# Attention scores and maxima as 64-row matmuls: one head in each half of TensorE's rows

## The chip, the cores and the metric

The program runs on one core of one Trainium2 chip. The metric is device time in microseconds, the median of several executions. The engines have short names in the profile: PE is TensorE (PEld its weight loads), DVE is VectorE, ACT is ScalarE, POOL is GpSimd and SP is SyncE. Each works through its own instructions in order and waits on semaphores for the others.

## What is computed

A stack of four blocks, each added to its input after a layer norm: causal attention with 16 heads of 8 channels, a mixture of 8 experts, causal attention with ALiBi biases, and a mixture of 14 experts. The input is 16 sequences of 512 tokens with 128 channels, all fp32. The parts that matter here are the two attentions:

```
q, k = ...                                   # (16, 16 heads, 512, 8)
scores = einsum('bhqd,bhkd->bhqk', q, k) * scale      # layer 1 adds -slope * distance
scores = where(causal, scores, -inf)
attn = softmax(scores, axis=-1)
out = einsum('bhqk,bhkd->bqhd', attn, v)
x = x + layernorm(out @ Wo)
```

## The kernel before, in words

**Stacks.** q and k are split into three bf16 terms each, and six products of terms, 8 channels each, stand below one another: 48 rows. Rows for the ALiBi bias and for the query's negated maximum follow. A head takes 64 rows, so two heads share the 128 partitions: heads of half 0 on rows 0 to 63, heads of half 1 on rows 64 to 127. `q_stack` holds both heads of a pair at once, in three buffers for three batches. `k_stack` holds every pair twice, `[P, NB, 2, PAIRS, T]`: with half 0 the rows 64 to 127 are zero, with half 1 the rows 0 to 63. A matmul over all 128 rows then gives the scores of one head alone. The zeros are set once per layer by two DVE memsets (L572, L573), for which SP waits (`rows_set`) before it loads a stack.

**The sweep.** `attention_tensor`, `attention_vector` and so on each run the same body for every batch, in 16 slots. At any time one batch has its scores and weighted sums, the next one its maxima, the one after that its projections, and older ones their output and routing.

**Scores.** `scores(slot, half_of_quad)` is called twice a slot, 32 times a batch. A call fills two PSUM banks of `s_ps`, one for each half, with keys on the partitions and 512, 384, 256 or 128 queries in the columns. Each bank begins with a matmul that adds the causal mask to its first 128 columns (L175) and goes on with the scores (L177). ScalarE takes both banks in one exponential (L374). `weigh` multiplies the result with v as four matmuls of 32 columns of the array each (L193).

**Maxima.** Softmax needs each query's maximum first. `max_group(ph, g)` computes scores the other way round, queries on the partitions, for 4, 2 or 1 heads: a mask matmul (L210), then one per head (L215), into one of two banks of `m_ps`. DVE reduces the bank (L466) and frees it. PE waits until group g - 2 has been reduced. There are 44 groups a batch. `max_schedule` spreads them over the slots, between the score groups.

**Helpers.** Transposes and projections of other batches (`heads_turned` L235, `project_x` L243, `project_q` L256, `finish_y` L294, the routing's L1102 to L1145 and others) stand between, all in the bank `misc`.

**What sets the order.** It is the order of the code on each engine. The stacks go through DRAM: POOL and DVE split q and k (L546, L626, L632, L637), SP writes the parts (L724) and loads the stacks (L765, L766) once the previous scores are done.

Of the kernel before, what the change touches and what calls it, by code (L numbers as in the profile page):

```python
# [4 lines left out]
F32 = mybir.dt.float32  # L5
# [7 lines left out]
P = 128  # L13
# [12 lines left out]

MAX_GROUPS = [(qt, h0, n) for qt, n in ((0, 4), (1, 2), (2, 1), (3, 1)) for h0 in range(0, 8, n)]
MG = len(MAX_GROUPS)
# [20 lines left out]
class Attention:  # L49
# [9 lines left out]
    def __init__(self, stack, ctx, nc, x_sb):  # L59
        def sb(name, shape, dt=F32):  # L60
            return stack.enter_context(nc.sbuf_tensor(name, shape, dt))

        def sem(name):
# [4 lines left out]
        self.q_stack = sb("q_stack", [P, NB, PAIRS, T], BF16)  # L68
        self.k_stack = sb("k_stack", [P, NB, 2, PAIRS, T], BF16)

# [37 lines left out]
            "y_full y_ready y_stats y_var y_rstd y_normed".split())  # L108
        (self.x_ready, self.xn_eps, self.y_eps, self.v_zeroed, self.v_set, self.rows_set, self.rows_written) = (sem(name) for name in
            "x_ready xn_eps y_eps v_zeroed v_set rows_set rows_written".split())  # L110

# [28 lines left out]
def attention_tensor(pe, nc, A, W, R, Q=None):  # L140
# [6 lines left out]
    def body(n, turn):  # L147
# [14 lines left out]
        def scores(slot, half_of_quad):  # L162

            j, kt = divmod(slot, TT)
            pair, g = 2 * j + half_of_quad, 2 * slot + half_of_quad
            if slot == 0 and half_of_quad == 0:
                pe.wait_ge(A.max_loaded, 64 * now + 32)
            if slot == SLOTS // 2 and half_of_quad == 0:
                pe.wait_ge(A.max_loaded, 64 * now + 64)
            if begun(GROUPS * now + g - 1):  # L170
                pe.wait_ge(A.probs_ready, GROUPS * now + g - 1)
            for half in range(2):
                bank = W.s_ps[:, 2 * (g % 2) + half, :]

                mm(bank[:, 0:P], W.causal[:, :], W.ident16[:, :], start=True, stop=False,  # L175
                   skip_group_check=True)
                last = mm(bank[:, 0:T - kt * P],  # L177
                          A.k_stack[:, cur, half, pair, kt * P:(kt + 1) * P],
                          A.q_stack[:, cur, pair, kt * P:T], start=False, stop=True, skip_group_check=True)
            last.then_inc(A.scores_full, 1)  # L180
# [18 lines left out]
        def max_group(ph, g):  # L199
# [5 lines left out]
            if begun(count - 1):  # L205
# [3 lines left out]

            mm(bank[:, :, keys - P:keys], W.ident16[:, :],  # L210
               W.causal[:, :].unsqueeze(1).to_broadcast([P, heads, P]), start=True, stop=False,
               skip_group_check=True)
            for h in range(h0, h0 + heads):
                half, pair = h // 4, 4 * ph + h % 4
                last = mm(bank[:, h - h0, :], A.q_stack[:, nxt, pair, qt * P:(qt + 1) * P],  # L215
                          A.k_stack[:, nxt, half, pair, 0:keys], start=False,
                          stop=(h == h0 + heads - 1), skip_group_check=True)
# [232 lines left out]
def attention_vector(dve, nc, A, W, R, Q=None):  # L450
# [5 lines left out]
    def body(n, turn):  # L456
# [60 lines left out]
        for slot in range(SLOTS):  # L517
# [51 lines left out]

            if slot == 1 and isinstance(n, int) and n == -2:  # L570

                v.memset(A.k_stack[64:P, :, 0, :, :].bitcast(F32), 0.0)  # L572
                v.memset(A.k_stack[0:64, :, 1, :, :].bitcast(F32), 0.0).then_inc(A.rows_set, 1)  # L573
            if slot == 2 and has(n - 2):
# [113 lines left out]
def attention_sync(sp, nc, A, W, R, Q, X):  # L688
# [4 lines left out]
    def body(n, turn):  # L693
# [61 lines left out]
        if has(n + 2):  # L755
            sp.wait_ge(A.parts_written, 2 * WRITES * (now + 3))
            sp.sem_inc(W.passed, 1)
            if begun(GROUPS * now):
                sp.wait_ge(A.scores_full, GROUPS * now)
                sp.sem_inc(W.passed, 1)  # L760
            if isinstance(n, int) and n == -2:
                sp.wait_ge(A.rows_set, layer + 1)
            for half in range(2):
                rows = slice(64 * half, 64 * half + 64)
                sp.dma_start(A.q_stack[rows, new, :, :], W.stack_dram[0, :, half]).then_inc(A.stack_loaded, 16)  # L765
                sp.dma_start(A.k_stack[rows, new, half, :, :], W.stack_dram[1, :, half]).then_inc(A.stack_loaded, 16)  # L766

# [818 lines left out]
def sandwich(nc, x, consts, weights, out):  # L1586

    with ExitStack() as ctx:
# [11 lines left out]
        def constant(name, ap, rows=None):  # L1600
# [7 lines left out]
        x_sb = sb(ctx, "x", [P, TILES, C])  # L1608
        (W.ident, W.ident16, W.causal, W.before, W.ones16, W.ones32) = (constant(name, consts[name]) for name in
            "ident ident16 causal before ones16 ones32".split())  # L1610
        (W.zeros, W.upto, W.partition, W.numbers, W.regions, W.minus_half) = (constant(name, consts[name]) for name in
# [28 lines left out]
        constants_loaded, x_first, x_rest, stored = (sem(s) for s in ("constants_loaded", "x_first", "x_rest", "stored"))  # L1640
        W.passed = sem("passed")
        all_loaded = (constants_loaded, 16 * len(loads))
        bufs = routing_buffers(ctx, nc)
# [61 lines left out]
        def _(pe):  # L1705
            pe.wait_ge(*all_loaded)
            for layer in range(2):
                attention_tensor(pe, nc, A, W, R[layer])
# [15 lines left out]
        def _(dve):  # L1724
            dve.wait_ge(*all_loaded)
            R[1].kept = bufs["kept"]
            for layer in range(2):
# [128 lines left out]
```

## Time and profile before

| What | Value |
|---|---|
| Median of 3 executions | 2878.29 us (2874.03 to 2881.54) |
| Span of the profiled execution, first to last instruction | 2908.9 us |
| Mean granted TensorE clock over the span | 0.897 |
| PE matmul busy | 2058.9 us, 71% |
| DVE busy | 1942.3 us, 67% |
| ACT busy | 1283.7 us, 44% |
| POOL busy | 1256.3 us, 43% |

The profiled execution is one of its own, told here by its span; it lies 1.1% above the median of the timed ones. Busy shares are means over very different stages: attention of layer 0 runs from about 60 to 1050 us and that of layer 1 from about 1480 to 2420, with tables, experts and the final sums in between and behind. A PE matmul's duration in the profile includes its way through the array, so neighbouring matmuls overlap in the records; what a matmul costs in a stream is read from start to start.

### The profile page before, as it was taken

Reading aid. Unit: us, or ns where it says so; the run is one execution under the profiler, and the core shown is the slowest. Engines: PE = TensorE matmul, PEld = TensorE weight load, DVE = VectorE, ACT = ScalarE, POOL = GpSimd, SP = SyncE. Lnnn points to the kernel's source line nnn. Section 1 sums busy time; section 2 is a strip of 40 time slices with the busy share of each in tenths; the row PEclk is TensorE's granted clock in tenths of the full one; section 3 lists DMA queues with packets and bytes.
Section 4 is the critical chain, followed back from the end, with each engine's and each line's share of the span. In section 5 each row is a group of like instructions: output and inputs, shape, how many; then the busy total and the mean of one; then the engine's idle time right before and its main releaser. Section 6 shows DMA issues by size and latency. Waiting matters only on the chain.

```text
span 2908.9 us, 64066 instructions
## 1 busy us (share of the span) xinstructions
PE 2058.9 (71%) x17502; PEld 1322.7 (45%) x17686; DVE 1942.3 (67%) x6008; ACT 1283.7 (44%) x2474; POOL 1256.3 (43%) x1461
## 2 busy tenths in 40 slices
PE   2898888888878842999538887878788884488100
PEld 1444444444444422999414444444444442477100
DVE  3778877787888753444467788878888864444355
ACT  0455444455445521777305544444444453366100
POOL 1114444444454355333443344445445324422676
PEclk9899999999999965999769999999999996699555
DMA  5322233222223031222242343333423223233232
GB/s 142 87 71 68 76 85 83 65 64 65 79 78 97 15 87 35 70 69 69 68 117 73 92 104 80 83 89 92 107 78 83 82 56 96 68 96 96 82 87 79
DMA packets 232110, 233.67 MB, mean 80 GB/s; under 512 B 30668, under 2 KB 211852, under 8 KB 223596
## 3 DMA queue, kind: packets, MB, share of 16 engines
q1 hardware_dynamic: 172608, 176.55, 22.7%
q0 software_dynamic: 17088, 35.03, 4.3%
q10 hardware_dynamic: 42156, 18.91, 2.3%
q8 instruction: 130, 2.13, 0.3%
q14 instruction: 128, 1.05, 0.1%
HBM read 128.02 MB, written 103.42 MB: 80 GB/s over the span
## 4 chain that ended last, share of the span: by engine, by line
PE 34%; DVE 25%; issue 18%; POOL 9%; DMA 5%; ACTq 3%; ACT 3%; SPq 1%; DVEq 1%; another core or an unknown queue 0%; POOLq 0%
DVE neg_max L466 9%; PE m_ps L215 5%; PE s_ps L1343 4%; PE m_ps L1353 4%; PE o_ps L193 4%; POOL last_got_sb L1193 4%; DMA k_stack<-stack_dram 4%; PE s_ps L177 4%; PE m_ps L210 3%; PE s_ps L175 2%; DVE route_shared L905 2%; ACTq L1390 2%; PE misc L235 2%; DVE route_stats L894 1%; DVE stats L500 1%
## 5 line engine op out<-in xcount | busy, mean ns | idle before, releaser
L466 DVE TENSOR_REDUCE neg_max<-m_ps 128x1 f32<-128x384 f32 (+3 forms) x1408 | 856.4, 635 | 270.1 <-PE m_ps L215 234.9
L374 ACT ACTIVATE probs<-s_ps 128x1024 f32<-128x1024 f32 (+3 forms) x1024 | 692.8, 703 | 629.4 <-PE s_ps L177 575.3
L210 PE MATMUL m_ps<-causal_sb,ident_sb 128*128 128x128 bf16 (+2 forms) x1408 | 359.9, 256 | 297.7 <-DVE neg_max L466 213.7
L215 PE MATMUL m_ps<-k_stack,q_stack 128*128 128x128 bf16 (+3 forms) x1984 | 502.3, 310 | 0.0
L177 PE MATMUL s_ps<-q_stack,k_stack 128*128 128x384 bf16 (+3 forms) x1928 | 482.0, 302 | 0.0
L175 PE MATMUL s_ps<-ident_sb,causal_sb 128*128 128x128 bf16 x2048 | 415.9, 224 | 21.8 <-issue 13.8
L193 PE MATMUL o_ps<-probs,v_aug 128*32 128x512 f32 (+3 forms) x4096 | 388.2, 450 | 3.8 <-issue 2.0
L210 PEld LDWEIGHTS m_ps<-causal_sb,ident_sb 128*128 128x128 bf16 x1408 | 139.6, 99 | 460.2 <-DVE neg_max L466 358.7
L1180 POOL DMA_INDIRECT sorted_in<-route_rows,route_row x256 | 258.1, 1008 | 121.1 <-issue 64.4
L1375 ACT ACTIVATE x_hidden<-s_ps,x_tile_tail 128x128 f32<-128x128 f32 x828 | 244.4, 367 | 100.0 <-PE s_ps L1343 66.5
L1439 POOL COPY x_tile_w<-x_w 128x512 f32 (+1 forms) x278 | 151.9, 547 | 305.9 <-PE s_ps L1343 305.9
L1343 PE MATMUL s_ps<-x_rows_t,x_tile_w 128*128 128x128 f32 x1656 | 239.8, 282 | 30.8 <-ACT x_hidden L1375 22.8
L177 PEld LDWEIGHTS s_ps<-q_stack,k_stack 128*128 128x128 bf16 x2048 | 204.8, 100 | 103.6 <-issue 21.8
L175 PEld LDWEIGHTS s_ps<-ident_sb,causal_sb 128*128 128x128 bf16 x2048 | 201.9, 101 | 89.9 <-issue 59.1
L215 PEld LDWEIGHTS m_ps<-k_stack,q_stack 128*128 128x128 bf16 x2048 | 198.0, 102 | 75.1 <-issue 11.0
L1343 PEld LDWEIGHTS s_ps<-x_rows_t,x_tile_w 128*128 128x128 f32 x1656 | 210.4, 194 | 45.5 <-POOL x_tile_w L1439 36.0
L1353 PE MATMUL m_ps<-x_tile_tail,x_hidden 128*128 128x128 f32 x1656 | 230.8, 276 | 0.3 <-DVE x_out L1421 0.3
L1353 PEld LDWEIGHTS m_ps<-x_tile_tail,x_hidden 128*128 128x128 f32 x1656 | 208.0, 193 | 0.5 <-issue 0.5
L617 POOL TENSOR_SCALAR rstd<-mean_var 128x4 f32<-128x4 f32 x64 | 14.6, 228 | 446.3 <-DVE mean_var L505 445.8
L1421 DVE TENSOR_TENSOR x_out<-m_ps,x_tile_tail 128x128 f32<-128x128 f32 x278 | 80.7, 290 | 163.7 <-PE m_ps L1353 163.1
L1065 POOL TENSOR_SCALAR route_rstd<-route_mean_var 128x4 f32<-128x4 f32 x64 | 14.7, 230 | 355.8 <-DVE route_mean_var L899 355.8
L1193 POOL DMA_INDIRECT route_shared<-sorted_out,route_got_row x128 | 133.5, 1043 | 42.2 <-issue 41.3
(173 smaller groups left out, 3112.1 us busy)
## 6 DMA issues: line engine op xcount, KB each, us to landing
q_stack<-stack_dram SPq DMA_DIRECT2D x64, 512.0 KB
k_stack<-stack_dram SPq DMA_DIRECT2D x64, 512.0 KB
stack_dram<-part SPq DMA_DIRECT2D x64, 384.0 KB
x_rows<-sorted_in SPq DMA_DIRECT2D x278, 64.0 KB, 1.8
sorted_out<-x_out ACTq DMA_DIRECT2D x278, 64.0 KB, 1.6
stack_dram<-part SPq DMA_DIRECT2D x64, 256.0 KB
stack_dram<-part SPq DMA_DIRECT2D x64, 128.0 KB
kept_dram<-route_shared SPq DMA_DIRECT2D x16, 256.0 KB, 2.3
```

Source lines behind the costliest of these rows:

```text
L175: mm(bank[:, 0:P], W.causal[:, :], W.ident16[:, :], start=True, stop=False, skip_group_check=True)
L177: last = mm(bank[:, 0:T - kt * P], A.k_stack[:, cur, half, pair, kt * P:(kt + 1) * P], A.q_stack[:, cur, pair, kt * P:T], start=False, sto ...
L193: last = mm(W.o_ps[32 * c:32 * c + 32, kt * P:T], A.v_aug[:, buf, kt, 4 * j + c, :], A.probs[:, g % 4, half, 0:T - kt * P], start=(kt == 0 ...
L210: mm(bank[:, :, keys - P:keys], W.ident16[:, :], W.causal[:, :].unsqueeze(1).to_broadcast([P, heads, P]), start=True, stop=False, skip_gro ...
L215: last = mm(bank[:, h - h0, :], A.q_stack[:, nxt, pair, qt * P:(qt + 1) * P], A.k_stack[:, nxt, half, pair, 0:keys], start=False, stop=(h ...
L374: do(A.probs[:, g % 4, :, 0:T - kt * P], W.s_ps[:, 2 * (g % 2):2 * (g % 2) + 2, 0:T - kt * P], ACT.Exp, scale=SCALE).then_inc(A.probs_read ...
L466: v.tensor_reduce(A.neg_max[:, ph, qt, h0:h0 + heads], W.m_ps[:, g % 2, 0:heads * (qt + 1) * P].rearrange("p (h k) -> p h k", h=heads), AX ...
L1180: pool.indirect_dma_start(W.sorted_in, bass.IndirectOffsetOnAxis(ap=R.row[:, turn, t, j:j + 1], axis=0), R.rows[:, turn, t, :], None).then ...
L1193: pool.indirect_dma_start(R.got[buf][:, t, j, :], None, W.sorted_out[0:R.slots * P, :], bass.IndirectOffsetOnAxis(ap=R.got_row[:, turn, t, ...
L1343: last = mm(W.s_ps[:, i, f * P:(f + 1) * P], X.tile_w1[:, i, f * P:(f + 1) * P], X.rows_t[:, i, :], start=True, stop=True)
L1353: last = mm(W.m_ps[:, i, 0:C], X.hidden[:, (k - 1) % 4, f * P:(f + 1) * P], X.tile_tail[:, (k - 1) % 4, f * C:(f + 1) * C], start=(f == 0) ...
L1375: last = nc.scalar.activation(X.hidden[:, (k + 1) % 4, f * P:(f + 1) * P], W.s_ps[:, i, f * P:(f + 1) * P], func, bias=X.tile_tail[:, (k + ...
```

## The change

Scores, maxima and masks become matmuls over 64 rows. `k_stack` loses the dimension with the zero halves, and the memsets and the semaphore `rows_set` with it. A head's scores use rows 0 to 63 or rows 64 to 127 of the array only. The two halves of a score group are issued alternately: the mask of both, then the scores of both.

A mask of 128 keys against an identity doesn't fit 64 rows, so it comes in two parts of 64 columns. `later_keys` is the old constant, loaded twice, once for each half of the partitions. `earlier_queries` is its counterpart for the maxima, made on DVE by five instructions at the start, for which PE waits (`masks_made`). `MAX_GROUPS` is ordered so that groups alternate between the halves; numbers and sizes are the same.

```diff
-MAX_GROUPS = [(qt, h0, n) for qt, n in ((0, 4), (1, 2), (2, 1), (3, 1)) for h0 in range(0, 8, n)]
+MAX_GROUPS = [(qt, h0 + 4 * half, n) for qt, n in ((0, 4), (1, 2), (2, 1), (3, 1)) for h0 in range(0, 4, n)
+              for half in range(2)]
...
-        self.k_stack = sb("k_stack", [P, NB, 2, PAIRS, T], BF16)
+        self.k_stack = sb("k_stack", [P, NB, PAIRS, T], BF16)
...
+            banks = [W.s_ps[:, 2 * (g % 2) + half, :] for half in range(2)]
+            for part in range(2):
+                for half in range(2):
+                    rows = slice(64 * half, 64 * half + 64)
+                    mm(banks[half][:, 64 * part:64 * part + 64], W.later_keys[rows, part, :], W.ident16[rows, rows],
+                       start=part == 0, stop=False, skip_group_check=True)
             for half in range(2):
-                bank = W.s_ps[:, 2 * (g % 2) + half, :]
-
-                mm(bank[:, 0:P], W.causal[:, :], W.ident16[:, :], start=True, stop=False,
-                   skip_group_check=True)
-                last = mm(bank[:, 0:T - kt * P],
-                          A.k_stack[:, cur, half, pair, kt * P:(kt + 1) * P],
-                          A.q_stack[:, cur, pair, kt * P:T], start=False, stop=True, skip_group_check=True)
+                rows = slice(64 * half, 64 * half + 64)
+                last = mm(banks[half][:, 0:T - kt * P],
+                          A.k_stack[rows, cur, pair, kt * P:(kt + 1) * P],
+                          A.q_stack[rows, cur, pair, kt * P:T], start=False, stop=True, skip_group_check=True)
             last.then_inc(A.scores_full, 1)
...
-            mm(bank[:, :, keys - P:keys], W.ident16[:, :],
-               W.causal[:, :].unsqueeze(1).to_broadcast([P, heads, P]), start=True, stop=False,
-               skip_group_check=True)
+            rows = slice(64 * (h0 // 4), 64 * (h0 // 4) + 64)
+            for part in range(2):
+                at = keys - P + 64 * part
+                mm(bank[:, :, at:at + 64], W.earlier_queries[rows, part, :],
+                   W.ident16[rows, rows].unsqueeze(1).to_broadcast([64, heads, 64]), start=part == 0, stop=False,
+                   skip_group_check=True)
             for h in range(h0, h0 + heads):
-                half, pair = h // 4, 4 * ph + h % 4
-                last = mm(bank[:, h - h0, :], A.q_stack[:, nxt, pair, qt * P:(qt + 1) * P],
-                          A.k_stack[:, nxt, half, pair, 0:keys], start=False,
+                pair = 4 * ph + h % 4
+                last = mm(bank[:, h - h0, :], A.q_stack[rows, nxt, pair, qt * P:(qt + 1) * P],
+                          A.k_stack[rows, nxt, pair, 0:keys], start=False,
                           stop=(h == h0 + heads - 1), skip_group_check=True)
...
-            if slot == 1 and isinstance(n, int) and n == -2:
-
-                v.memset(A.k_stack[64:P, :, 0, :, :].bitcast(F32), 0.0)
-                v.memset(A.k_stack[0:64, :, 1, :, :].bitcast(F32), 0.0).then_inc(A.rows_set, 1)
...
-            if isinstance(n, int) and n == -2:
-                sp.wait_ge(A.rows_set, layer + 1)
...
-                sp.dma_start(A.k_stack[rows, new, half, :, :], W.stack_dram[1, :, half]).then_inc(A.stack_loaded, 16)
+                sp.dma_start(A.k_stack[rows, new, :, :], W.stack_dram[1, :, half]).then_inc(A.stack_loaded, 16)
...
+            for half in range(2):
+                rows = slice(64 * half, 64 * half + 64)
+                for part in range(2):
+                    last = nc.vector.tensor_scalar(W.earlier_marks[rows, part, :], W.numbers[rows, 0:P], W.partition[rows, 0:1],
+                                                   float(64 * (part - half)), ALU.subtract, ALU.is_lt)
+            last.then_inc(marks_made, 1)
+            dve.wait_ge(marks_made, 1)
+            nc.vector.tensor_scalar(W.earlier_queries[:, :, :], W.earlier_marks[:, :, :], NEG, None,
+                                    ALU.mult).then_inc(masks_made, 1)
```

On TensorE, in slot 6 of a batch in layer 0's steady loop, one score group, a maximum group, the weighted sum and a helper (`heads_turned`) follow each other. Before:

```order
L171 REGISTER_ALU
L175 MATMUL s_ps<-ident_sb,causal_sb 128x128
L177 MATMUL s_ps<-q_stack,k_stack 128x256
L175 MATMUL s_ps<-ident_sb,causal_sb 128x128
L177 MATMUL s_ps<-q_stack,k_stack 128x256
L206 REGISTER_ALU
L210 MATMUL m_ps<-causal_sb,ident_sb 128x128
L215 MATMUL m_ps<-k_stack,q_stack 128x512
L193 MATMUL o_ps<-probs,v_aug 32x384 x4
L235 MATMUL misc<-ident_sb,quad 128x128 x4
```

And in the changed kernel, at the same place:

```order
L172 REGISTER_ALU
L177 MATMUL s_ps<-ident_sb,later_keys_sb 128x64 x4
L181 MATMUL s_ps<-q_stack,k_stack 128x256 x2
L210 REGISTER_ALU
L217 MATMUL m_ps<-ident_sb,earlier_queries_sb 128x64 x2
L222 MATMUL m_ps<-k_stack,q_stack 128x512
L197 MATMUL o_ps<-probs,v_aug 32x384 x4
L242 MATMUL misc<-ident_sb,quad 128x128 x4
```

The score group has six matmuls in place of four, with its two scores side by side, and the maximum group has two masks in place of one. Nothing else moved.

On DVE, at the very start of the program, before:

```order
L1723 UNCONDITIONAL_BRANCH
L600 MEMSET route_seen 128x7
L500 BN_STATS stats<-x_sb 128x6 x4
L505 BN_AGGR mean_var<-stats 128x2 x4
L510 TENSOR_SCALAR xn<-x_sb,mean_var,rstd 128x128 x4
L572 MEMSET k_stack 64x3x2048
L573 MEMSET k_stack 64x3x2048
L546 CAST part<-rest 128x512 x2
```

And in the changed kernel:

```order
L1731 UNCONDITIONAL_BRANCH
L1737 TENSOR_SCALAR earlier_marks_sb<-numbers_sb,partition_sb 64x128 x4
L1741 TENSOR_SCALAR earlier_queries_sb<-earlier_marks_sb 128x256
L603 MEMSET route_seen 128x7
L507 BN_STATS stats<-x_sb 128x6 x4
L512 BN_AGGR mean_var<-stats 128x2 x4
L517 TENSOR_SCALAR xn<-x_sb,mean_var,rstd 128x128 x4
L553 CAST part<-rest 128x512 x2
```

Five instructions for the masks come ahead of the first statistics, and the two memsets ahead of the casts are gone.

## Rows read from the trace of the kernel before

**Rows 1.** The page: busy time of each engine, and the granted clock in 40 slices.
```profile
PE 2058.9 (71%) x17502; PEld 1322.7 (45%) x17686; DVE 1942.3 (67%) x6008; ACT 1283.7 (44%) x2474; POOL 1256.3 (43%) x1461
...
PEclk9899999999999965999769999999999996699555
```

**Rows 2.** Windows: seven batches of layer 0, eight of layer 1, one 3.4 us stretch.
```profile
core 0: us, PE busy (x) PEld busy (x) DVE busy (x) ACT busy (x) POOL busy (x), PEclk, DMA share, GB/s
453.80:895.00 441.20, 357.28 (x3090) 202.04 (x3129) 356.16 (x1072) 218.63 (x337) 204.24 (x217) 0.98 0.28 74
1697.00:2178.10 481.10, 384.98 (x3420) 220.14 (x3466) 392.10 (x1210) 228.62 (x369) 226.39 (x248) 0.98 0.34 91
571.40:574.80 3.40, 3.40 (x24) 1.71 (x22) 2.36 (x7) 0.77 (x2) 0.00 (x0) 0.50 0.03 5
```

**Rows 3.** The chain's shares by line, layer 0's window, then layer 1's.
```profile
by line: issue 16.9%; DVE neg_max L466 13.2%; PE m_ps L215 8.1%; PE o_ps L193 6.4%; PE s_ps L177 5.3%; PE m_ps L210 4.7%; DVE route_shared L905 4.6%; PE s_ps L175 3.4%; PE misc L235 2.9%; DVE route_stats L894 2.5%; DVE stats L500 2.5%; DVE 
...
by line: issue 18.0%; DVE neg_max L466 14.5%; PE m_ps L215 6.9%; DMA k_stack<-stack_dram 4.7%; PE o_ps L193 4.6%; PE s_ps L177 4.5%; PE m_ps L210 4.2%; PE s_ps L175 2.2%; DVE max_rest L479 2.1%; DVE route_shared L1216 2.1%; PE misc L294 1.9
```

**Rows 4.** Waits of DVE (us in total, times, longest), layer 0's window, then layer 1's.
```profile
DVE neg_max L466 <- PE m_ps L215: 48.1, 45, 3.5
DVE recip L492 <- PE misc L235: 12.1, 16, 0.9
...
DVE neg_max L466 <- PE m_ps L215: 43.9, 54, 2.2
DVE recip L492 <- PE misc L235: 8.9, 11, 0.9
```

**Rows 5.** Timeline of PE (start us, duration us): score groups of 128 and 512 columns.
```profile
556.54 0.22 PE L175 MATMUL s_ps<-ident_sb,causal_sb 128*128 128x128 bf16 x1
556.59 0.22 PE L177 MATMUL s_ps<-q_stack,k_stack 128*128 128x128 bf16 x1
...
556.76 0.22 PE L210 MATMUL m_ps<-causal_sb,ident_sb 128*128 128x128 bf16 x1
...
589.37 0.22 PE L175 MATMUL s_ps<-ident_sb,causal_sb 128*128 128x128 bf16 x1
...
589.91 0.22 PE L210 MATMUL m_ps<-causal_sb,ident_sb 128*128 128x128 bf16 x1
```

**Rows 6.** Timeline of PE: small matmuls, each with weights of its own.
```profile
603.12 0.22 PE L1143 MATMUL misc<-route_chosen,ones_sb 128*128 128x24 bf16 x3
603.20 0.18 PE L1145 MATMUL misc<-route_seen,ones_sb 128*128 128x32 bf16 x1
```

**Rows 7.** Timeline of PE: a 64-row helper, L193's column groups, full-array helpers.
```profile
558.15 0.33 PE L215 MATMUL m_ps<-k_stack,q_stack 128*128 128x384 bf16 x1
558.41 1.16 PE L274 MATMUL misc<-wku_sb,gelu 64*128 64x128 f32 x8
...
580.65 1.06 PE L193 MATMUL o_ps<-probs,v_aug 128*32 128x512 f32 x8
...
584.53 0.33 PE L215 MATMUL m_ps<-k_stack,q_stack 128*128 128x384 bf16 x1
584.70 0.60 PE L243 MATMUL misc<-ident_sb,xn 128*128 128x128 f32 x4
...
591.68 1.02 PE L256 MATMUL misc<-xn_t,wq_sb 128*128 128x512 f32 x2
```

**Rows 8.** Timeline around the memsets: start of layer 0, then of layer 1.
```profile
34.39 5.18 DVE L573 MEMSET k_stack<- 64x6144 f32 x1 [1.32 <-issue]
...
36.18 1.15 POOL L632 TENSOR_TENSOR rest<-full,part 128x512 f32<-128x512 f32 x1
...
39.50 0.35 DVE L546 CAST part<-rest 128x512 bf16<-128x512 f32 x1
...
1458.74 0.35 DVE L546 CAST part<-rest 128x512 bf16<-128x512 f32 x1
...
1461.20 1.17 POOL L637 TENSOR_TENSOR part<-rest,part 128x512 bf16<-128x512 f32 x1
...
1491.30 1.11 DVE L510 TENSOR_SCALAR xn<-x_sb,mean_var,rstd 128x128 f32<-128x128 f32 x4
```

More of the change, by code:

```diff
@@ L108, in __init__ @@
             "y_full y_ready y_stats y_var y_rstd y_normed".split())
-        (self.x_ready, self.xn_eps, self.y_eps, self.v_zeroed, self.v_set, self.rows_set, self.rows_written) = (sem(name) for name in
-            "x_ready xn_eps y_eps v_zeroed v_set rows_set rows_written".split())
+        (self.x_ready, self.xn_eps, self.y_eps, self.v_zeroed, self.v_set, self.rows_written) = (sem(name) for name in
+            "x_ready xn_eps y_eps v_zeroed v_set rows_written".split())
 def max_schedule():
@@ L1608, in sandwich @@
         x_sb = sb(ctx, "x", [P, TILES, C])
-        (W.ident, W.ident16, W.causal, W.before, W.ones16, W.ones32) = (constant(name, consts[name]) for name in
-            "ident ident16 causal before ones16 ones32".split())
+        (W.ident, W.ident16, W.before, W.ones16, W.ones32) = (constant(name, consts[name]) for name in
+            "ident ident16 before ones16 ones32".split())
+        W.later_keys = sb(ctx, "later_keys", [P, 2, P], BF16)
+        for half in range(2):
+            loads.append((W.later_keys[64 * half:64 * half + 64, :, :], consts["causal"].rearrange("(s r) k -> r s k", s=2)))
+        W.earlier_queries = sb(ctx, "earlier_queries", [P, 2, P], BF16)
+        W.earlier_marks = sb(ctx, "earlier_marks", [P, 2, P])
         (W.zeros, W.upto, W.partition, W.numbers, W.regions, W.minus_half) = (constant(name, consts[name]) for name in
@@ L1641, in sandwich @@
         W.passed = sem("passed")
+        marks_made, masks_made = sem("marks_made"), sem("masks_made")
         all_loaded = (constants_loaded, 16 * len(loads))
@@ L1706, in _ @@
             pe.wait_ge(*all_loaded)
+            pe.wait_ge(masks_made, 1)
             for layer in range(2):
@@ L1725, in _ @@
             dve.wait_ge(*all_loaded)
+            for half in range(2):
+                rows = slice(64 * half, 64 * half + 64)
[6 more added lines that the diff above has]
+                                    ALU.mult).then_inc(masks_made, 1)
             R[1].kept = bufs["kept"]
```

## The prediction

> **What bounds the kernel now.** I read the page first. [rows 1] shows PE busy for 71% of the span and DVE for 67%, neither of them full, and the granted TensorE clock at nine tenths or more in nearly all slices of the two attention stages. So no engine alone is the bound, and a share of busy time does not say what a faster score is worth. I then cut two stretches out of the steady attention loops, each from one L510 instruction to the same one some batches later: seven batches of layer 0 and eight of layer 1 [rows 2]. A batch takes 441.2 / 7 = 63.0 us and 481.1 / 8 = 60.1 us. In both, DVE is busy for 81%. The chain of waits over the same stretches [rows 3] alternates between "DVE neg_max" and PE's own lines, with about a sixth of "issue", mostly small gaps between dependent DVE instructions. This is a ring of two engines that work in order: PE makes a maximum group, DVE reduces it, PE may be two groups ahead at most. The waits [rows 4] give the ceiling for anything done to PE: DVE waits for PE 48.1 + 12.1 us in seven batches, 8.6 us a batch, and 43.9 + 8.9 us in eight, 6.6 us a batch. No saving on PE can take more than about 16 x (8.6 + 6.6) = 243 us.
>
> What the change touches directly is the score groups, lines L175 and L177. They hold 5.3 + 3.4 = 8.7% of the chain in layer 0, which is 5.5 us a batch, and 4.5 + 2.2 = 6.7% in layer 1, 4.0 us a batch [rows 3].
>
> **The score group, step by step.** Today it is mask, score, mask, score, strictly one after another. Start to start, the rows of [rows 5] give 0.05 to 0.06 us for a 128-column mask, and 0.22 us for the whole group at 128 columns and 0.54 at 512. That is 0.11 us of masks and twice the columns of one score; at the mean of the four sizes (320 columns) it is 0.38 us. There are 32 groups a batch, 12.2 us.
>
> Afterwards there are four masks of 64 columns and two scores, alternating between rows 0 to 63 and rows 64 to 127. If the two row groups work at once, a score pair costs the columns of one score, 0.136 us at the mean. For the masks, two bounds: pairs at once cost 2 x 0.028 = 0.06 us; one after another 4 x 0.028 = 0.11. The small matmuls of [rows 6], each with its own 128-column weights, start every 0.025 us or so, so 0.028 is no faster than what the engine already does. Add the stagger between partners: 7 ns by the column groups below, or 0.025 at most. The group then takes 0.20 to 0.27 us instead of 0.38, a saving of 48% down to 30%. I take 41%, nearer to full overlap, because of the next row.
>
> No row shows two row groups at once. The nearest are the column groups of [rows 7]: the eight 512-column fp32 matmuls of L193, four 32-column groups in two rounds, take 1.06 us together, while two such matmuls of L256 on the whole array take 1.02. Four run in the time of one. So this array does overlap matmuls in disjoint parts of it; that it also does so for rows is my assumption. The Trainium skill (TensorE: Matmul & The Clock Gate, "Part 3: Packing small matmuls — row/col tiling") says matmuls in different row groups run concurrently too, four of them 3.07 times as fast; no row here shows it, and the number isn't used below.
>
> At 41%, the chain loses 0.41 x 5.5 = 2.3 us a batch in layer 0 and 0.41 x 4.0 = 1.6 in layer 1: 16 x 3.9 = **63 us**. The bounds give 46 and 73.
>
> **What it adds on PE: changes of array shape.** [rows 7] has the pair that matters. L215 with 384 columns is followed 0.17 us later by a full-array matmul (L243), and 0.26 us later by the 64-row L274. The difference of 0.09 us is the price of going between the whole array and 64 rows. Now scores and maxima, most of what PE does, are 64-row, and every full-array helper between them pays on both sides. In layer 0, thirteen helpers a batch are full-array (L235 four times, L243, L256, L284, L294, L1102, L1111, L1119, L1128, L1141 with what follows it). Five come right behind a weigh group (L193, 32 columns), where a change of shape existed, and add one; eight add two: 21. L263 and L274, already 64-row, save 1 and 2, so 18 net. Layer 1 has the same number of full-array helpers (L265 and L276 for L1102 and L1111), six behind a weigh, and nothing to save: 20. At 0.093 us this is 1.7 and 1.9 us of PE a batch. Of the chain, PE's lines in [rows 3] are some 31% and 25%, with the smaller lines that the row cuts off about 35%; so 0.6 us a batch, 32 batches, **+20 us**. If all of it lay on the chain it would be 32 x 1.8 = 57 us.
> The Trainium skill (TensorEngine Tiling (Array Packing), "Key Properties") says that changing the tiling mode, not just the tile, drains TensorE. That speaks against this change, and the trace agrees, with 0.09 us for it; the page has no price.
>
> **Maxima.** A group's heads all lie in one half, so nothing inside it overlaps: two masks of 64 columns per head replace one of 128, about 0.056 us either way. Only two neighbouring groups in opposite halves can overlap, four times a batch, at most 0.2 us each, and there PE often waits for DVE anyway. Bounds 0 and 9 us gained on the chain; I take 3. The new order of the groups changes which heads, not sizes.
>
> **Start.** Layer 0: the two DVE memsets of 5.18 us go [rows 8]. The second held back the cast at 39.50; its input was there at 36.18 + 1.15 = 37.33, so 2.2 us. In return five mask instructions stand ahead of DVE's first work and PE's: 1.11 us for four full tensor_scalars, so 1.0 to 1.5. Layer 1: the cast at 1458.74 waited likewise, but POOL took up its result only at 1461.20, behind gathers, so 0 to 5 us. Together **-2 us**. One more constant is loaded beside 33, hidden by the others. Key stack transfers keep bytes and order.
>
> **What takes part of it back.** Saved 2 us a batch on PE brings DVE forward, and DVE with its busy time and gaps fills most of a batch; paths through it that are now slightly shorter take over. And where PE waits, its clock may fall: [rows 2] has a 3.4 us stretch at clock 0.50 (1.2 GHz), with PE busy all through it by the records and doing half the work. A clock of 0.98 over 441 us is 4% at the lower level, five such stretches in seven batches. A few more of them cost up to 1.7 us of PE each, a third of it on the chain. For both I take back a third of the net: **+15 us**. Bounds are 0 and all of it.
>
> **Sum.** -63 + 20 - 3 - 2 + 15 = -33 us. The profiled execution's span, 2908.9 us, lies 1% over the median of the timed runs, 2878.3; a 1% scale changes a term of 33 us by 0.3. So 2876 us for a profile like this one, and **2845 us** for the median, 1.2% faster.
>
> **Rivals.**
> A, the forecast: overlap happens and part of it reaches the end. From -73 + 16 (little on the chain from shape changes) - 9 - 5, about -70, up to -46 + 25 + 12, about -9: 2808 to 2869 us. Chance 0.68.
> B, overlap happens and DVE or the clock takes all of it. For it: DVE at 81%, and its issue gaps on top. Against: 8.6 and 6.6 us a batch of DVE waiting for PE. Its clock form: one more 3.4 us stretch per batch costs 1.7 x 0.4 = 0.7 us, 22 us in all. It gives 2867 to 2887, middle 2877. Chance 0.17.
> C, the other side: the row groups do not work at once. The score pair then costs both scores' columns, masks 4 x 0.028 = 0.11 us as before, saving nothing, while the shape changes stay: +20 - 2 = +18, 2896 us, up to +55, 2933, if most of them lie on the chain. The point from which this mechanism decides: the overlap must save more than the 0.6 us a batch that the changes of shape cost on the chain, of 5.5 and 4.0 us of scores there, so some 13% of a score group. Against C is the fourfold overlap of L193 alone. Chance 0.15, the case in which the change doesn't do what it says.
>
> **Range and chances.** A measurement of this kernel can tell about 0.3%, 9 us. A reaches faster almost wholly, B is same with a little on either side, C is slower. Faster 0.70, same 0.14, slower 0.16. The range 2808 to 2885 holds A and most of B and leaves out C, the lower tail of A and the rest.
>
> **What the profile after would show.** Overlap: the two scores of a group start within 0.03 us of each other instead of 0.11 to 0.27; a 512-column group takes 0.28 to 0.35 us, not 0.54. Shape changes: 0.09 us more between a 64-row group and each full-array helper. Path: L175's and L177's successors fall from 8.7% and 6.7% of the chain to 5 and 4. DVE waits for maxima shrink from 6.9 to about 5 us a batch, and PE's for DVE grow. Start: the first maximum about 1 us earlier. I am wrong if score partners don't overlap, if a 64-row matmul is slower to start or load than the rows above, or if the granted clock spends clearly more than 4% of the loops at its lower level.

## The result, and the profile after

The changed kernel takes 2981.99 us (median of 4, 2957.68 to 2996.44) against 2879.91 us: ratio 1.0351, 95% interval 1.0302 to 1.0400. I had forecast 2845 us and a range of 2808 to 2885, so the sign is wrong, and the time lies above the top even of rival C. The profile below is of the longest of these executions, 2996.44 us.

Matmuls and loop structure did what the prediction said. The next fence is the timeline of PE in the changed kernel (start us, duration us), one score group of 384 columns between a helper (L291) and a maximum group (L217, L222).

```profile
420.44 0.66 PE L291 MATMUL misc<-ident_sb,heads_out 128*128 128x128 f32 x4 [0.26 <-ACT full L404]
421.03 0.23 PE L177 MATMUL s_ps<-ident_sb,later_keys_sb 64*128 64x64 bf16 x4
421.10 0.33 PE L181 MATMUL s_ps<-q_stack,k_stack 64*128 64x384 bf16 x2
421.26 0.22 PE L217 MATMUL m_ps<-ident_sb,earlier_queries_sb 64*128 64x64 bf16 x4
421.32 0.38 PE L222 MATMUL m_ps<-k_stack,q_stack 64*128 64x512 bf16 x2
421.63 1.07 PE L197 MATMUL o_ps<-probs,v_aug 128*32 128x512 f32 x8
```

The two scores take 0.33 us together, which is the duration of one, and four masks take 0.23. From the group's start to the next group it is 0.23 us; the upper bound of the prediction gave 0.30 for this size, and one after another it would be 0.44. So the row groups overlap fully here. In the next rows two maximum groups of opposite halves overlap as well.

The page shows what did not hold. These are its lines on busy time, the clock and the chain.

```profile
span 2994.2 us, 71164 instructions
...
PE 2092.2 (70%) x21142; PEld 1272.1 (42%) x21142; DVE 1917.9 (64%) x6009; ACT 1278.9 (43%) x2474; POOL 1246.2 (42%) x1461
...
PEclk9998778797779775899857888888887878699655
...
PE 37%; DVE 23%; issue 14%; POOL 10%; DMA 6%; ACT 3%; ACTq 3%; SPq 2%; DVEq 1%; POOLq 0%
```

Against [rows 1], the nines of the clock in the attention stages have become sevens and eights, and the share of PE in the chain has risen to 37%, though each score group is shorter. In the kernel before it was 34%:

```profile
PE 34%; DVE 25%; issue 18%; POOL 9%; DMA 5%; ACTq 3%; ACT 3%; SPq 1%; DVEq 1%; another core or an unknown queue 0%; POOLq 0%
```

The windows below are cut as in [rows 2]: seven batches of layer 0, eight of layer 1, and one stretch at the lower level.

```profile
core 0: us, PE busy (x) PEld busy (x) DVE busy (x) ACT busy (x) POOL busy (x), PEclk, DMA share, GB/s
476.20:940.80 464.60, 368.65 (x3895) 194.66 (x3889) 356.77 (x1073) 219.22 (x337) 203.45 (x217) 0.83 0.26 70
1746.90:2256.20 509.30, 395.56 (x4328) 205.99 (x4325) 391.03 (x1210) 226.26 (x369) 225.97 (x248) 0.82 0.32 86
848.40:868.90 20.50, 19.11 (x146) 10.45 (x148) 10.72 (x27) 6.83 (x11) 10.97 (x11) 0.50 0.63 156
```

A batch takes 66.4 and 63.7 us, 3.3 and 3.5 more than before. The granted clock fell from 0.98 to 0.83 and 0.82: of its two levels, 2.4 and 1.2 GHz, the lower holds for 34 to 35% of the time instead of about 5%. It comes more often and lasts longer: in the two windows of the kernel before, 13 stretches are at the lower level and each rises again after 3.4 us; here there are 44, and in the longest PE works at half speed for 20.5 us while it is busy 93% of them. DVE's waits for PE, the ceiling of [rows 4], grew instead of shrinking. Layer 0's window, then layer 1's:

```profile
DVE neg_max L473 <- PE m_ps L222: 59.5, 66, 3.9
DVE recip L499 <- PE misc L242: 21.5, 20, 2.2
...
DVE neg_max L473 <- PE m_ps L222: 64.8, 80, 2.4
DVE recip L499 <- PE misc L242: 24.2, 16, 2.2
```

That is 11.6 us a batch instead of 8.6, and 11.1 instead of 6.6. PE's own waits at L217 for DVE grew too, as forecast: from 47.2 to 69.6 us in layer 0's window and from 68.6 to 85.9 in layer 1's. So the changed kernel does have more pauses on PE, which is where theory 1 below starts.

### The profile page after: what moved, and what is told of

Its sections match the earlier page's. It is cut to its first block, busy times and chain, and to the rows that moved or that the text cites. A ratio compares the mean times of both kernels' runs of the same rounds, so it can differ in the third digit from the quotient of the medians.

```text
span 2994.2 us, 71164 instructions
## 1 busy us (share of the span) xinstructions
PE 2092.2 (70%) x21142; PEld 1272.1 (42%) x21142; DVE 1917.9 (64%) x6009; ACT 1278.9 (43%) x2474; POOL 1246.2 (42%) x1461
## 3 DMA queue, kind: packets, MB, share of 16 engines
q14 instruction: 128, 1.05, 0.1%
## 4 chain that ended last, share of the span: by engine, by line
PE 37%; DVE 23%; issue 14%; POOL 10%; DMA 6%; ACT 3%; ACTq 3%; SPq 2%; DVEq 1%; POOLq 0%
DVE neg_max L473 8%; PE o_ps L197 7%; PE s_ps L1344 4%; PE m_ps L1354 4%; PE m_ps L222 4%; DMA k_stack<-stack_dram 4%; POOL last_got_sb L1194 4%; PE m_ps L217 3%; PE misc L242 2%; PE s_ps L181 2%; PE misc L301 2%; DVE route_shared L906 2%; PE s_ps L177 2%; ACTq L1391 1%; DVE route_stats L895 1%
## 5 line engine op out<-in xcount | busy, mean ns | idle before, releaser
L217 PE MATMUL m_ps<-ident_sb,earlier_queries_sb 64*128 64x64 bf16 (+2 forms) x2816 | 376.9, 227 | 368.7 <-DVE neg_max L473 291.4
L222 PE MATMUL m_ps<-k_stack,q_stack 64*128 64x128 bf16 (+3 forms) x2048 | 533.8, 352 | 0.0
L217 PEld LDWEIGHTS m_ps<-ident_sb,earlier_queries_sb 64*128 64x128 bf16 x2816 | 227.5, 104 | 608.2 <-DVE neg_max L473 470.3
L197 PE MATMUL o_ps<-probs,v_aug 128*32 128x512 f32 (+3 forms) x4096 | 456.9, 522 | 1.5 <-issue 0.9
L181 PE MATMUL s_ps<-q_stack,k_stack 64*128 64x512 bf16 (+3 forms) x2048 | 442.1, 338 | 0.0
L177 PE MATMUL s_ps<-ident_sb,later_keys_sb 64*128 64x64 bf16 x4096 | 352.4, 205 | 21.5 <-issue 17.4
L177 PEld LDWEIGHTS s_ps<-ident_sb,later_keys_sb 64*128 64x128 bf16 x4096 | 213.8, 99 | 193.5 <-issue 131.8
L222 PEld LDWEIGHTS m_ps<-k_stack,q_stack 64*128 64x128 bf16 x2048 | 203.0, 111 | 8.2
L181 PEld LDWEIGHTS s_ps<-q_stack,k_stack 64*128 64x128 bf16 x2048 | 153.3, 102 | 0.0
L1194 POOL DMA_INDIRECT last_got_sb<-sorted_out,route_got_row x128 | 128.4, 1003 | 45.6 <-issue 39.1
```

What stands on the lines that cost most here:

```text
L177: mm(banks[half][:, 64 * part:64 * part + 64], W.later_keys[rows, part, :], W.ident16[rows, rows], start=part == 0, stop=False, skip_group ...
L181: last = mm(banks[half][:, 0:T - kt * P], A.k_stack[rows, cur, pair, kt * P:(kt + 1) * P], A.q_stack[rows, cur, pair, kt * P:T], start=Fal ...
L197: last = mm(W.o_ps[32 * c:32 * c + 32, kt * P:T], A.v_aug[:, buf, kt, 4 * j + c, :], A.probs[:, g % 4, half, 0:T - kt * P], start=(kt == 0 ...
L217: mm(bank[:, :, at:at + 64], W.earlier_queries[rows, part, :], W.ident16[rows, rows].unsqueeze(1).to_broadcast([64, heads, 64]), start=par ...
L222: last = mm(bank[:, h - h0, :], A.q_stack[rows, nxt, pair, qt * P:(qt + 1) * P], A.k_stack[rows, nxt, pair, 0:keys], start=False, stop=(h ...
L1194: pool.indirect_dma_start(R.got[buf][:, t, j, :], None, W.sorted_out[0:R.slots * P, :], bass.IndirectOffsetOnAxis(ap=R.got_row[:, turn, t, ...
```

## Experiments

Two theories of the lower clock. **Theory 1:** overlapping shortens PE's work, the pauses grow, and the clock falls in them. **Theory 2:** a 64-row matmul with nothing beside it lets the clock fall however busy PE is. A third question is what the changes of array shape cost. In each pair of clock values below the first is layer 0's window, the second layer 1's.

### No overlap, still 64 rows

```diff
-                    rows = slice(64 * half, 64 * half + 64)
+                    rows = slice(0, 64)
```
in the masks, the scores and the maxima. Half of the heads are computed from the other half's rows.

> The changed kernel, but both heads of a pair are computed from rows 0 to 63, so no two matmuls can overlap; heads of half 1 get half 0's scores, so the output is not the reference's. Theory 1 (the clock falls because overlapping leaves TensorE with pauses): a batch's scores take 12 us of PE again as in the kernel before, the pauses fill up, the granted clock in the loops returns to 0.95 or more, and the time comes near the kernel before plus the shape changes, 2885 to 2920 us. Theory 2 (64-row matmuls let the clock fall whether they overlap or not): the clock in the loops stays at 0.83 or below although PE is busier, and with the overlap gone the time is above the changed kernel's, 3020 to 3100 us.

Measured: 3223.55 us (3144.14 to 3271.08). The executions scatter by 4%; the shortest is 9% above the kernel before, and its mean clock over the span, 0.79, is still below the 0.81 to 0.83 of the changed kernel. The two windows are from an execution of 3227.76 us.

```profile
493.00:1023.40 530.40, 501.76 (x3887) 266.05 (x3886) 358.31 (x1072) 225.26 (x337) 203.93 (x217) 0.71 0.23 62
1860.30:2437.80 577.50, 528.45 (x4330) 272.82 (x4329) 387.95 (x1210) 235.94 (x368) 226.12 (x248) 0.73 0.28 76
```

PE is busy for 95% of layer 0's window, more than in any other kernel here, and has the lowest clock, 0.71. (A part of that busy time is a result of the low clock, at which matmuls take longer.) So pauses are not what keeps the clock low, and theory 1 falls in its simple form. They are where it starts to be low, though. The next fence shows the longest stretch at the lower level and the 3.4 us ahead of it:

```profile
517.40:623.10 105.70, 104.42 (x623) 53.37 (x623) 59.31 (x172) 36.23 (x52) 32.37 (x35) 0.50 0.18 48
513.90:517.30 3.40, 1.78 (x16) 1.36 (x13) 3.03 (x11) 1.02 (x1) 1.61 (x2) 1.00 0.68 231
```

PE had paused, the clock fell, and then it stayed at 0.50 for 106 us with PE busy for 99% of them. PE had paused ahead of every other fall as well, in the windows of this run, of the kernel before and of the changed kernel, and in those shown below of the run with partners, its control and the two runs with one part of the change. What differs is what follows: in the kernel before the clock is back after 3.4 us each time, with 64 rows and nothing beside them often not. So what holds of theory 2 is that such matmuls keep the clock low however busy PE is; the fall itself still follows a pause. The time is above theory 2's range, in the shortest execution too; why the loss is so large I did not take apart.

### More work for PE

Behind each `weigh` but a quad's last, `rep` = 4 or 2:

```diff
+            if kt < TT - 1:
+                for _ in range(rep):
+                    for c in range(4):
+                        mm(W.o_ps[32 * c:32 * c + 32, 0:2 * P], W.zeros[:, 0:16].bitcast(BF16),
+                           W.zeros[:, :].bitcast(BF16), start=False, stop=False, skip_group_check=True)
```

> The changed kernel, and behind every weighted sum but a quad's last 16 more matmuls of 256 columns with zero weights, four column groups at once, that add zeros to the same bank: 0.43 us of whole-array work at the full clock, 12 times a batch, mostly where PE would wait for DVE. If the lower clock is what costs, it returns to 0.92 or more in the loops and the kernel gets faster by being given more work, 2880 to 2940 us. If the clock is only a companion and the cause is shape changes or order, the added 5 us a batch cost up to a third on the chain: 3000 to 3040 us.

Measured: 2953.37 us, ratio 1.0231 (1.0201 to 1.0261), so 29 us less than the changed kernel with 5 us a batch of useless work added.

```profile
458.20:902.20 444.00, 362.54 (x5234) 210.54 (x5229) 350.47 (x1073) 216.23 (x337) 202.93 (x217) 0.93 0.28 74
1709.50:2222.10 512.60, 432.48 (x5873) 245.57 (x5868) 383.37 (x1209) 226.17 (x369) 225.62 (x248) 0.84 0.32 86
```

In layer 0 the clock rose to 0.93 and a batch takes 63.4 us, 2.9 less than in the changed kernel. In layer 1 it stayed at 0.84 and a batch takes 64.1, 0.4 more. The time follows the clock layer by layer. It missed the range I gave, 2880 to 2940; layer 1 gained nothing.

> The kernel before with the same 16 matmuls. Its clock is 0.98 in the loops, so there is little to win: up to 8 us from the clock, against 0 to 57 us of work on the chain. 2875 to 2930 us. Beside the run before this one it gives the price of the added work where the clock is already full.

Measured: 2919.80 us, ratio 1.0129 (1.0111 to 1.0147). Where the clock is at 0.97 to 0.99 anyway, the same work costs 38 us. If it costs the same in the changed kernel, it gave back about 38 + 29 = 67 us there before its own price; this is an estimate.

> Half of the added work of the run with 16 (8 matmuls, 0.21 us). If the clock is the cause, the time lies between the changed kernel and that run, 2920 to 2960 us, with a clock between 0.83 and that run's. If not, 2985 to 3015 us.

Measured: 2977.01 us, ratio 1.0327 (1.0310 to 1.0344), clock 0.83 and 0.84. Half the work raised the clock hardly at all and gained 5 us, within the scatter of the changed kernel. My expectation of half the effect missed.

### Partners for the maxima

The groups of one half now precede those of the other, and beside a group, in the other 64 rows, a matmul with zero weights adds zeros to the bank of the weighted sums. This is done where ScalarE can't be reading that bank, for 23 of the 44 groups.

```diff
+            if beside:
+                mm(W.o_ps[:, 0:heads * P], zeros, A.k_stack[other, nxt, 4 * ph, 0:heads * P], start=False, stop=False,
+                   skip_group_check=True)
...
+                if beside:
+                    mm(W.o_ps[:, 0:keys], zeros, A.k_stack[other, nxt, pair, 0:keys], start=False, stop=False,
+                       skip_group_check=True)
                 last = mm(bank[:, h - h0, :], A.q_stack[rows, nxt, pair, qt * P:(qt + 1) * P],
```

> The changed kernel, with a partner for the maxima: beside most maximum matmuls, in the other 64 rows, runs a matmul of the same columns with zero weights into the bank of the weighted sums, which adds zeros. The groups of one half come before those of the other, so that partners never meet. It costs the issue only, since partners overlap. Theory 2 (64 rows alone let the clock fall): the clock in the loops rises from 0.83 to 0.92 or more with hardly any PE time added, and the time falls to 2840 to 2920 us; at the full clock the overlap of the scores was to give 2845. If only the amount of PE time matters, the clock stays near 0.83 and the time at 2980 or above.

> Control of the run before: the changed kernel with that order of the maximum groups and no partners. Both theories: within 0.5% of the changed kernel, 2970 to 2995 us, clock 0.83 in the loops; a little slower, since neighbouring groups of opposite halves no longer overlap.

Measured: 2925.24 us with partners, ratio 1.0146 (1.0124 to 1.0167), and 2998.14 us for the control with the same order and none, ratio 1.0383 (1.0366 to 1.0400). The control lies 3 us above its range, and the partners give 73 us. Here is a group with them in the timeline of PE, then the two windows of this run, then those of the control.

```profile
606.05 0.22 PE L223 MATMUL m_ps<-ident_sb,earlier_queries_sb 64*128 64x64 bf16 x2
606.10 0.38 PE L229 MATMUL o_ps<-k_stack,zeros_sb 64*128 64x512 bf16 x1
606.10 0.38 PE L231 MATMUL m_ps<-k_stack,q_stack 64*128 64x512 bf16 x1
...
459.30:900.40 441.10, 352.99 (x4246) 184.56 (x4244) 357.33 (x1072) 216.90 (x337) 203.54 (x217) 0.92 0.28 74
1695.10:2185.70 490.60, 398.32 (x4739) 203.35 (x4736) 382.71 (x1210) 226.68 (x369) 225.79 (x248) 0.88 0.34 89
```

```profile
481.80:963.00 481.20, 398.73 (x3892) 205.58 (x3890) 359.49 (x1073) 219.87 (x337) 203.44 (x217) 0.81 0.26 68
1774.60:2271.20 496.60, 408.34 (x4330) 206.79 (x4328) 380.59 (x1209) 226.77 (x369) 225.57 (x248) 0.85 0.33 88
```

In the group shown the partner starts with the group's matmul and takes no time from it. Real results, their order and the shape changes are the same in both kernels; only the other 64 rows work or rest. The clock rises from 0.81 to 0.92 and from 0.85 to 0.88. The falls are nearly as many, 31 stretches at the lower level in the two windows against 33 in the control, but they last 190 us in all instead of 333, the longest 13.7 instead of 37.5. This is the cleanest evidence for theory 2: with the other 64 rows at work the clock comes back sooner. The time missed my range by 5 us.

> The run with partners, with partners also in slot 0 and no added work: two more of 44 groups. Theory 2: clock a little higher, 0.89 to 0.93, time 2910 to 2930 us, at or just below the run with partners.

Measured: 2921.09 us (2910.68 to 2934.60), ratio 1.0114 (1.0093 to 1.0136), clock 0.91 and 0.88: in range, and not to be told from the run with partners. It gives partners to 24 groups, one more and not two.

> The run with partners, partners also in slot 0, and 8 zero-weight matmuls (0.21 us) behind each weighted sum but a quad's last. Theory 2: the clock in the loops rises from 0.92 and 0.88 to about 0.95 in both layers; that gives back 20 to 30 us and the added work costs up to 20: 2890 to 2925 us. If the clock had been only a companion, the added work raises 2925 to 2940 or more.

Measured: 2943.79 us, ratio 1.0197 (1.0178 to 1.0216), clock 0.90 and 0.88. The added work did not raise the clock beyond what the partners had reached, so it only cost: 23 us against the run with partners also in slot 0. This expectation missed, and the time is the one I had written for a clock that is a companion only. The run does not decide that question, since the clock did not move in it.

### One part of the change alone

> Only the scores in 64-row pairs; maxima over 128 rows with the zero halves as before. Changes of array shape at every score group, about 60 more a batch, 5.6 us of PE, cost what the overlap saves. Theory 2: only the scores' pairs are half-row matmuls and they overlap, so the clock in the loops falls less than in the changed kernel, 0.90 to 0.95; time 2890 to 2950 us. If overlap and its pauses are the cause: clock near 0.83, time above 2980.

> Only the maxima over 64 rows, scores over 128 rows as before, so no two matmuls overlap but the same changes of shape as in the run before are paid. Theory 2: the maxima are the larger part of 64-row time (about 15 us a batch, nothing beside them), so the clock falls clearly, to 0.80 to 0.90, and the time is the highest of the two, 2980 to 3060 us. If overlap is the cause: clock 0.95 or more and 2900 to 2950 us.

Measured: the scores alone in 64-row pairs take 2900.65 us, ratio 1.0048 (1.0032 to 1.0065); the maxima alone over 64 rows 3003.65 us, ratio 1.0400 (1.0384 to 1.0416). First the windows of the scores alone, then of the maxima alone.

```profile
451.70:895.00 443.30, 367.31 (x3552) 166.44 (x3579) 357.36 (x1072) 219.40 (x337) 203.68 (x217) 0.94 0.28 74
1690.80:2170.60 479.80, 390.30 (x3945) 175.29 (x3976) 392.95 (x1209) 227.38 (x369) 226.21 (x248) 0.95 0.35 91
```

```profile
475.60:948.90 473.30, 424.60 (x3410) 208.59 (x3437) 359.94 (x1073) 225.20 (x337) 203.56 (x217) 0.89 0.26 69
1759.90:2268.40 508.50, 451.08 (x3785) 223.38 (x3816) 394.93 (x1210) 234.91 (x369) 225.88 (x248) 0.91 0.33 86
```

With overlap and PE busy for 81 to 83% the clock is 0.94 and 0.95; without any overlap and PE busy for 89 to 90% it is 0.89 and 0.91. The half that overlaps keeps most of the clock, the half that doesn't loses more of it, and it costs 117 us instead of 14. Theory 2's ranges of time held for both; layer 1's 0.91 lies just above its 0.80 to 0.90. Both kernels change shape at nearly every group, so part of their time is that. The scores alone lower the clock too, from 0.98; whether by more pauses or by something else was not separated.

> Only the scores in 64-row pairs, and both score groups of a slot next to each other, so that the array changes shape half as often: 32 changes a batch fewer, 3 us of PE. If changes of shape are what keeps that run at 2901 us, it comes to 2865 to 2885 us, below the kernel before. If the order of maxima and scores matters more (DVE gets its first group of a slot 0.3 us later), 2890 to 2930 us.

> Control: the kernel before with the two score groups of a slot next to each other. No change of shape is saved, since all is 128 rows. Within 0.5% of the kernel before, 2870 to 2900 us; whatever it gains or loses is the order's share in the run before this one.

```diff
             if has(n):
                 scores(slot, 0)
+                scores(slot, 1)
             for ph, g in groups[:1]:
                 max_group(ph, g)
```
with the later call gone. Measured: 2887.09 us with 64-row scores, ratio 1.0014 (1.0000 to 1.0027), and 2892.51 us for the kernel before in that order, ratio 1.0028 (1.0015 to 1.0041). The first is 14 us shorter than the run with the scores alone, 10 us by the ratios, and lies 2 us above my range of 2865 to 2885. Half as many changes of shape is the likely reason, since the same order makes the kernel before 0.3% slower. The intervals of the two meet, so that overlapping the scores pays in this order is possible and not shown. No version I ran is faster than the kernel before.

### Changes of shape alone

In the kernel before, ahead of each of the thirteen whole-array helpers, `count` = 1 or 3:

```diff
+def other_shape(nc, W):
+    for i in range(count):
+        rows = slice(0, 64 if i % 2 == 0 else P)
+        nc.tensor.matmul(W.misc[:, 0:1], W.ident16[rows, :], W.ident16[rows, 0:1], start=True, stop=True)
```

> The kernel before, with one 64-row matmul of a single column ahead of each of the thirteen whole-array helpers a batch: the array changes shape as often as the changed kernel adds before its savings (21 and 20 times a batch), and nothing else changes. By the prediction's term: 16 x 41 x 0.093 us x 0.35 = 21 us, 2906 us; if all of it lay on the chain, 61 us, 2946. If it costs no more than 10 us, the changes of shape are no part of the cause and the clock carries all of it.

> Three single-column matmuls ahead of each helper, 64, 128 and 64 rows: two more changes of shape each, some 46 to 47 a batch in all. About twice to three times the loss of the run with one; by the term of the prediction 21 + 2 x 13 x 32 x 0.093 x 0.35 = 48 us, 2933 us.

Measured: 2913.35 us, ratio 1.0105 (1.0090 to 1.0120), and 2966.80 us, ratio 1.0278 (1.0252 to 1.0304). The timeline of PE in the first shows the price:

```profile
603.29 0.17 PE L143 MATMUL misc<-ident_sb 64*128 64x1 bf16 x1
603.39 0.19 PE L1160 MATMUL misc<-route_chosen,before_sb 128*128 128x32 bf16 x1
```

0.10 us pass between a single column and the next matmul, where small matmuls of one shape start every 0.025 us or so [rows 6]. The run with the maxima alone shows the same price:

```profile
599.95 0.22 PE L178 MATMUL s_ps<-q_stack,k_stack 128*128 128x128 bf16 x1
600.10 0.23 PE L214 MATMUL m_ps<-ident_sb,earlier_queries_sb 64*128 64x64 bf16 x2
```

From 128 columns over the whole array to the first 64-row matmul it is 0.15 us, and 0.05 to 0.06 without a change [rows 5]. The mean granted clock of the span stayed 0.897, as before. 41 changes in two batches cost 1.05%, 30 us. That is a half of the 16 x 41 x 0.093 = 61 us of PE, where I had counted 35%. It is an upper bound for the changes, since the 26 added matmuls are in it, some 16 x 26 x 0.025 = 10 us more of PE. For the change's 38 it is at most about 28 us. The second run cost 82 us, 2.7 times as much for 93 changes instead of 41, and above my 48; it also adds two matmuls and their weight loads per helper.

## Why the prediction was wrong, point by point

**The step that failed** is "What takes part of it back". It allowed "a few more" stretches of 3.4 us at the lower clock, inside a term of +15 us, and even rival B's clock form stopped at one more per batch, 22 us. Measured were 44 stretches instead of 13 in the two windows, and many of them no longer ended after 3.4 us. In the changed kernel the lower level holds for 0.29 x 66.4 = 19 us more a batch in layer 0 and 0.30 x 63.7 = 19 us in layer 1. At half speed that is some 9.6 us of PE a batch; by the page's 37% of the chain, 16 x (9.6 + 9.6) x 0.37 = 114 us. This is an estimate, and a low one, for at the lower level PE holds far more of the chain than over the span. In the stretch of 20.5 us its lines are at least 81% of it:

```profile
by line: PE o_ps L197 21.1%; PE m_ps L222 10.8%; PE misc L242 10.2%; PE misc L1129 8.8%; DVE neg_max L473 8.4%; PE misc L281 7.5%; PE s_ps L181 6.7%; PE m_ps L217 6.3%; PE misc L1120 5.1%; PE s_ps L177 4.7%; issue 4.6%; DVE y L517 3.5%; DVE
```

With that share it would be 16 x 19.2 x 0.81 = 249 us. What was measured is the effect of the partners, which restore only part of the clock: 73 us. I had let the clock fall only "where PE waits", and took the zero halves for waste. A pause did stand ahead of every fall. But the zero halves were what kept the other 64 rows at work during the maxima, and without them the clock is slow to come back.

**The balance.** 114 (clock) + 28 (shape) - 1 (start) less 102 (measured) leaves 39 us that the overlap gave; with 249 for the clock it would be 174. The prediction had 63 + 3, with bounds of 46 and 82. So what the overlap is worth is not settled: it was never isolated at the full clock.

**Score group.** Right in mechanism; 0.23 us at 384 columns is the full overlap. The assumption carried over from L193's column groups held.

**Changes of shape.** The price, 0.09 us each, was right. The share on the chain is at most a half where I took 35%: up to 28 us where the term said 20.

**Maxima.** The term counted PE time alone, "about 0.056 us either way". That was right for the time and left out what mattered: with the scores as before, the maxima over 64 rows cost 4.0%.

**Start.** Right for layer 0. The mask instructions took 0.98 + 0.29 us as predicted. In the changed kernel's profile the first maximum is at 62.33 us, 1.6 later than before, but DVE began its first work 2.6 us later there, at 20.30 instead of 17.73, and that belongs to the execution: in the profiles of the eight other kernels with these mask instructions it began at 17.8 to 18.6, and in those of the six others without them at 17.6 to 19.5. From DVE's first work to the first maximum it is 42.0 us instead of 43.0, one earlier as forecast.

**Rivals.** C is refuted as a mechanism, since the row groups overlap. B's clock form named the right culprit, with a fifth of its size or less. A needed the clock of the kernel before.

**Open.** Whether the partners would bring the clock back wholly if all 44 groups had one wasn't tried: neighbouring groups of opposite halves would put their partners into the same bank at the same time, and ScalarE reads that bank in the rest. Why layer 1's clock hardly answered to the added work while layer 0's did is not settled either.

## What to carry to other kernels

Before you cut rows out of TensorE's matmuls, look at what the granted clock rests on: zero rows may cost nothing and still hold the clock. Leave matmuls that have no partner at full height. Row groups are for places where both halves are always filled at once, as in the scores; even there nothing was gained in this kernel, 2887.09 us against 2885.40. Price every change between array shapes at 0.1 us of PE, and when a matmul change loses time, compare the clock of equal windows before looking for waits.

## What the runs showed of the hardware that I had not expected

- With 64-row matmuls one after another, PE was busy 95% of a window at a granted clock of 0.71; with 128-row matmuls it had 0.98 at 81% busy. Ahead of every fall in the windows above PE had paused; with 64-row matmuls alone the clock then stayed at 0.50 for up to 106 us, with PE 99% busy.
- Zero-weight matmuls in the other 64 rows, which cost their group no time, raised the clock from 0.81 to 0.92 in one loop and from 0.85 to 0.88 in the other, and saved 73 us of 2998.
- Going between the whole array and 64 rows costs 0.09 us each time.
- Two 64-row matmuls of 384 columns take 0.33 us, the time of one.
